# Selective-scan layer, carry pass: TensorE turns C for two pairs of chunks, then makes the products of two pairs

**Profile.** The page is one execution under the profiler, slowest core; times in us unless marked ns, Lnnn a source line. Parts: engine busy times, 40 slices in busy tenths (PEclk is TensorE's granted clock), DMA queues, the critical chain, the costliest instruction groups (busy, mean ns, idle before and its releaser), DMA issues.

```text
span 1522.6 us, 45839 instructions; the slowest of 8 cores (1486.5 to 1522.6 us)
## 1 busy us (share of the span) xinstructions
PE 1328.9 (87%) x19928; PEld 940.1 (62%) x19928; DVE 903.8 (59%) x1320; ACT 696.8 (46%) x1538; POOL 528.1 (35%) x697
## 2 busy tenths in 40 slices
PE   5899999378889997879989999992889999888897
PEld 5887863145556864447888778531555578554577
DVE  2512247967883358993453213499599623699654
ACT  2344307335664446654334441263466543466451
POOL 7000004624665205564220000065066630266541
PEclk9999959789999999999989997796899999899999
DMA  4000000001000000020000000000010000100001
GB/s 79 2 1 1 1 0 0 0 1 24 4 4 3 2 11 14 4 44 3 17 27 2 1 1 1 0 0 0 2 24 4 3 2 2 22 4 3 2 3 43
DMA packets 25733, 13.84 MB, mean 9 GB/s; under 512 B 24704, under 2 KB 25280, under 8 KB 25408
## 3 DMA queue, kind: packets, MB, share of 16 engines
q1 hardware_dynamic: 24336, 10.62, 3.5%
q10 hardware_dynamic: 1200, 0.30, 0.2%
HBM read 4.57 MB, written 3.15 MB: 5 GB/s over the span
## 4 chain that ended last, share of the span: by engine, by line
PE 71%; DVE 19%; issue 6%; ACT 1%; DMA 1%; DVEq 1%; ACTq 0%; SPq 0%; PEldq 0%
PE bank L896 9%; DVE arena L1395 9%; PE bank L660 6%; PE bank L648 6%; PE bank L879 5%; PE bank L839 4%; PE bank L804 4%; PE bank L731 4%; PE bank L825 4%; PE bank L743 3%; PE bank L777 3%; PE bank L529 3%; PE bank L628 3%; PE bank L673 3%; DVE r L1475 2%
## 5 line engine op out<-in xcount | busy, mean ns | idle before, releaser
L1475 DVE TENSOR_TENSOR r<-a,tri 128x768 f16<-128x768 f16 x256 | 217.3, 850 | 5.7 <-PE bank L804 5.7
L384 POOL TENSOR_TENSOR arena<-arena 128x384 f32<-128x384 f32 x128 | 142.8, 1116 | 151.1 <-ACT arena L1117 134.2
L1117 ACT ACTIVATE arena<-bank 128x384 f32<-128x384 f32 x256 | 126.3, 493 | 142.5 <-PE bank L804 142.3
L1223 POOL TENSOR_TENSOR arena<-wsuf,arena 128x96 f32<-128x96 f32 x256 | 122.7, 499 | 173.0 <-ACT wsuf L1091 173.0
L1223 POOL TENSOR_TENSOR arena<-ecum,arena 128x96 f32<-128x96 f32 x256 | 116.3, 478 | 129.4 <-PE bank L879 118.1
L1395 DVE SCALAR_TENSOR_TENSOR arena<-arena,wconv 96x1024 f32<-96x1024 f32 x72 | 147.5, 2057 | 18.7 <-ACT arena L1027 16.7
L804 PE MATMUL bank<-r,after 128*128 128x384 f16 x512 | 127.4, 331 | 32.7 <-DVE r L1475 31.3
L1524 DVE TENSOR_TENSOR arena<-arena,bank 96x512 f32<-96x512 f32 x64 | 63.7, 996 | 145.8 <-PE bank L896 145.8
L896 PE MATMUL bank<-arena 32*32 32x128 f32 x3072 | 139.7, 274 | 1.6 <-ACT arena L1148 1.6
L1051 ACT ACTIVATE arena<-arena 96x256 f32<-96x256 f32 x256 | 136.5, 535 | 2.6 <-DVEq L345 2.6
L1148 ACT ACTIVATE arena<-bank 96x512 f32<-96x512 f32 x128 | 75.7, 594 | 130.8 <-PE bank L879 130.8
(11 more groups left out here) (169 smaller groups left out, 2288.7 us busy)
## 6 DMA issues: line engine op xcount, KB each, us to landing
arena<-dec SPq DMA_DIRECT2D x4, 780.0 KB, 8.3
arena<-in_x SPq DMA_DIRECT2D x2, 1536.0 KB, 12.8
out<-arena SPq DMA_DIRECT2D x8, 384.0 KB, 2.9
cst<-in_consts SPq DMA_DIRECT2D x1, 483.0 KB, 6.9
wbc<-in_wbc SPq DMA_DIRECT2D x1, 192.0 KB, 5.8
arena<-in_W2T ACTq DMA_DIRECT2D x1, 144.0 KB, 7.9
arena<-in_W ACTq DMA_DIRECT2D x1, 144.0 KB, 14.4
w1t<-in_W1T SPq DMA_DIRECT2D x1, 144.0 KB, 14.6
```

What stands on the lines that cost most here:

```text
L384: return eng.tensor_tensor(mk[:, c % WRING].rearrange("p (r t) -> p r t", r=R), ee[:, c % WRING].rearrange("p (r t) -> p r t", r=R), gm3[: ...
L1223: return tt(own_rows(c), rc(weight)[:, c, :].rearrange("p (g r) -> p g r", g=HALF).unsqueeze(3).broadcast_to((128, HALF, RH, N)), tok3[:, ...
L1475: v.tensor_tensor(r16[:, c % 2].rearrange("p k (t r) -> p k t r", r=R), a16[:, :, R * c:R * c + R].unsqueeze(2).broadcast_to((128, 2, Q, R ...
```

**Timings so far.**

| | us |
|---|---|
| median of 3 runs | 1515.49 (1514.88 to 1521.52) |
| the profiled execution, its own time | 1524.41 |
| its span on the slowest core (core 7) | 1522.6 |
| spans of the other seven cores | 1486.5 to 1507.8 |
| TensorE busy (matmuls) | 1328.9, 87% |
| VectorE, ScalarE, GpSimd busy | 903.8, 696.8, 528.1 |
| share of L896 (products of `carry`) in the chain that ended last | 9% |
| share of L879 (transposes of `turn_c`) in that chain | 5% |

**Task.**

```python
def step(h, inp):                       # over L = 4096 tokens, 4 directions x 6 heads
    dec, xu_t, b_t, c_t = inp
    h = dec[:, :, None, None] * h + xu_t[..., None] * b_t[:, :, None, :]   # state, 32 x 16 a head
    y = jnp.einsum('bkdn,bkn->bkd', h, c_t)
    return (h, y)
```

**Patch.** The two operations are issued for two pairs at a time: turn 0 to 3, carry 0 and 1, turn 4 and 5, carry 2 and 3, and so on, ending with carry 28 to 31. The order of the pairs within each operation, the waits, the banks and the rings are the same, and the other engines' programs are not touched.

```diff
-                    skewed([(0, turn_c), (-1, carry)], NP)
+                    def two_pairs(op):
+                        def both(k):
+                            for p in (2 * k, 2 * k + 1):
+                                op(p)
+                        return both
+
+                    skewed([(0, two_pairs(turn_c)), (-1, two_pairs(carry))], NP // 2)
                     ph.meet(wait=o == 0)
```

**Estimate beforehand.** The prediction took TensorE to bound the carry passes: 1.86 + 40.6 + 3.71 gave 46.2 us a pass against 51.5, 21 us less in four passes, about 1 us taken off, so 1495.5 us, range 1489 to 1504.

**After the run.** New time over old: 0.9887, so faster.

| | before | after |
|---|---|---|
| median, us | 1515.18 (1514.88 to 1521.52, 4 runs) | 1499.6 (1495.48 to 1503.27, 4 runs) |
| ratio | | 0.9887, 95% interval 0.985 to 0.9923 |
| span of the slowest core, us | 1522.6 (core 7) | 1498.5 (core 2) |
| spans of all cores, us | 1486.5 to 1522.6 | 1479.3 to 1498.5 |
| one carry pass, any core and any of the four, us | 51.47 | 46.35 |

A pass runs from its first transpose to the end of its last product. It is the same on all eight cores to 0.03 us, so it can be compared far better than the whole kernel. In some runs the cores of one die hold a lower clock and the time is some per cent longer: every ratio here leaves such runs out, while the medians and ranges are of all runs.

What follows compares the result with a forecast made beforehand.

Steps and rivals of the forecast that it cites:

- TensorE bounds the pass, and the extra time at each change is its own: Carry passes: TensorE limits at 1.60 us a period; changing kind costs 0.14 and 0.16 us, with no other engine waited for.
- The sum of 46.2 us a pass: One carry pass, first transpose to last product's end: from 51.5 to 46.2 us, 5.3 less, 21 in four passes.
- first product after 1.86 us: Start of a pass: sixteen transposes before the first product, 1.86 us, also filling the 0.40 us wait for the first copy.
- a round 2.90: Middle of a pass: 14 rounds of 0.87 + 1.03 + 0.43 + 0.57 = 2.90 us, making 40.6.
- the last four pairs 3.71: End of a pass: the last four pairs of products take 1.10 + 3 x 0.87 = 3.71 us.
- 1 us off for switches that hide less well: Four carry passes: about 1 us taken off the 21 us gain for switches that hide less well.
- The other engines keep up: Each 2.90 us round asks two 0.60 us copies of ScalarE and one 1.31 us add of VectorE; both have a round's slack.
- The clock as the way to no gain: Four passes, 185 us: clock at 0.9 would return about 20 us, leaving about 1516; chance of within 0.5% was 0.07.
- The whole, 1495.5 us: Whole kernel: predicted 1495.5 us, range 1489 to 1504; chance of faster by over 0.5% was 0.90.

**Why the prediction held: the switches between tiled and untiled matmuls.**

In a carry pass TensorE transposes C for 32 pairs of chunks (four transposes a pair) and multiplies it with the entering states (24 recorded matmuls a pair); a launch has four such passes. The main cause of the outcome is that TensorE pays about 0.29 us for a return trip between the transposes, which use the array as one 128x96 piece, and the products on 32x32 tiles, and that the two-pair order makes about half as many trips. A carry pass fell from 51.47 to 46.35 us, four passes from 205.9 to 185.4, and the kernel from 1515.18 to 1499.6 us (ratio 0.9887, interval 0.985 to 0.9923).

The traces give the count of changes from one kind to the other in a pass. At half of 0.29 us each, they give the length of the pass to 0.2 us in every order of the tiled products that no other engine held up in its rounds:

| order | changes a pass | pass, us | less than before, us | of it changes x 0.145 | the rest |
|---|---|---|---|---|---|
| before | 61 | 51.47 | | | |
| two pairs at a time | 29 | 46.35 | 5.12 | 4.6 | 0.5, most of it the wait of 0.40 for the first copy |
| one pair, products two pairs behind | 59 | 50.74 | 0.73 | 0.3 | 0.4, the same wait |
| half a pair at a time | 119 | 59.67 | -8.20 | -8.4 | 0.2, the same wait down to 0.18 |
| four pairs at a time, row passes | 13 | 44.48 | 6.99 | 7.0 | 0.0: the same wait gone, 0.5 lost at the start |

- *TensorE bounds the pass, and the extra time at each change is its own.* Held. With the products only moved one pair further behind the transposes the period stayed at 1.60 us and the kernel unchanged (ratio 1.0001, interval 0.9976 to 1.0025). With twice the changes a pair took 1.89 us instead of 1.60. The prediction said that no other engine is waited for at a change; before the change the profile names GpSimd in front of most transposes, but the pause there is the same 0.17 us where it names none, and what GpSimd had just made was needed only three pairs later. The prediction called the cost the step from one kind to the other and did not say what in the kind costs. Four untiled products of a pair in place of twelve tiled ones point to the tiling for this kernel: 1.86 us a pair one pair at a time and 3.72 for two, no cost left to save, with the same waits at the boundaries. Their weight loads were twice as long (0.27 us for 0.13), so that a cost of the boundary hides behind them isn't ruled out by a run of its own.
- The Trainium skill, TensorEngine Tiling (Array Packing), section Key Properties, says that changing the tiling mode, and not just the tile, drains TensorE. The sizes here fit it, though no trace shows the drain itself: four transposes in a row take 0.43 us and 0.57 before tiled products, 24 products in a row 0.87 to 0.88 and 1.03 before transposes, which makes about 0.14 us from transposes to tiled products and 0.15 back, and between transposes and untiled products no such cost is seen.
- *The sum of 46.2 us a pass.* Measured 46.35. Its terms: first product after 1.86 us, measured 1.88; a round 2.90, measured 2.91; the last four pairs 3.71, measured 3.72. The prediction took 1 us off for switches that hide less well. The gain was 20.5 us for 21.2, but the shortfall is 0.01 us a round, the last digit of the rows, so that switches hide less well isn't shown.
- *The other engines keep up.* Held for two pairs, with 1.34 us between a copy's end and the products that need it. Four pairs at a time use the slack up: the row passes fell further to 44.48 us, but the column passes rose to 52.8, since ScalarE's squares wait for VectorE's add (3.57 us) in front of the copies that the next transposes need. That kernel took 1505.0 us, where two pairs took 1498.05 on the same chip.
- *The clock as the way to no gain.* The prediction gave as the strongest rival that the denser passes would be granted 0.9 of the clock and return the gain. It did not come: the granted clock in the passes is 1.00 before and after, on all cores.
- *The whole, 1495.5 us.* Measured 1499.6, 4 us above, inside the range of 1489 to 1504. The step that missed is the plain addition of the passes' gain to the median: the medians fell by 15.6 us, on another chip by 25.8. The passes are the same in both, so what differs lies in the stretches outside them, whose code is the same. They took 1281 to 1317 us on the cores of the one profiled run of before and 1294 to 1313 of after. The spread lies mostly in two of them, the start up to the first pass (452 to 471 us on the cores before) and the stretch between the second and third pass (463 to 477). That the 4 us came out this small is in part luck. That the shorter passes have any part in the spread isn't shown: on the other chip the mean over all cores and runs fell by 22.7 us, 2 more than the passes.

**What to carry to other kernels.**

Where a loop alternates matmuls on 32x32 tiles with untiled ones, compare the span of n alike matmuls in a row with the period of the loop; if no other engine is waited for, the difference is the price of the changes, and issuing two rounds of each kind at a time about halves it, here with no more memory, as the rings were already four deep. A name of an engine beside a wait is an inference: look when that engine's result was needed. Before going to larger groups, look for work on another engine that stands in program order between the copies: the larger group lengthens its wait, and then it can bound the loop. A change of a few us in a stage is best judged by the length of the stage on every core, which before and after agreed to 0.03 us, while the spans of the cores differed by 19 to 36.

**What the runs showed of the hardware.**

The cores of one launch differ in the clock granted to the same code. In the trace of before, stretch 200 to 225 us, before any changed instruction, core 5 and core 7 (columns as in the stretches above):

```profile
200.00:225.00 25.00, 22.87 (x102) 11.25 (x101) 11.40 (x21) 3.83 (x7) 0.00 (x0) 1.00 0.00 0
```

```profile
200.00:225.00 25.00, 25.00 (x98) 16.99 (x97) 12.30 (x14) 0.00 (x0) 0.00 (x0) 0.50 0.00 0
```

Core 7 was granted half the clock (1.2 of 2.4 GHz). Both cores had been at 1.00 from 150 to 175 us with TensorE busy 24 of 25 us; from 175 to 200 core 7 fell to 0.76 and core 5 stayed at 1.00. Core 7 reached its first carry pass at 469.6 us, core 5 at 457.2. A like stretch in the second image, near 925 to 950 us, also shows half clock on some cores and not on others. What decides which core falls stays open.

The 96x96 products in fp32 took 0.177 us each recorded matmul (1.42 / 8), the transposes of the same 128 columns 0.11; their weight loads took 0.27 and 0.13 us. What makes the products' loads longer stays open.
